# Staging wk and wq in other buffers, and a new order of the query evacuations on ScalarE and VectorE

## The edit

wk gets a staging buffer of its own where chunk 2 of x lay, and wq moves to where chunk 3 lay; wk waits for chunk 2 of the query sweep and wq for chunk 3. The ring that wk leaves is given to the transfers after wq, which thereby get other places in it. ScalarE evacuates both query banks ahead of the first split of wq, and copies v's first bank and the high part of q's first half between the two splits of wq. VectorE finishes both query banks ahead of the remainder of wq. The split of wo also waits for wk's remainder, since its place overlaps both staging buffers.

```diff
         if kind == "kv":
             slot = (c % STAGES, None)
             before = n - STAGES if n >= STAGES else None
-        elif kind == "wq":
-            slot, before = (STAGES, c), None
+        elif kind in ("wk", "wq"):
+            slot, before = (STAGES + (kind == "wq"), c), None
         else:
 
             ring = halves if n < JOB["f", 0] else halves[:4]
-            slot = ring[(n - CC - 2 * (n > JOB["wq", 0])) % len(ring)]
+            slot = ring[(n - CC - 4 * (n > JOB["wq", 0])) % len(ring)]
...
-    stage_wq = [at(f"wq_stage{i}", [P, HE], F32, B_XS + 16384 + 4096 * i) for i in range(2)]
+    stage_wk = [at(f"wk_stage{i}", [P, HE], F32, B_XS + 16384 + 4096 * i) for i in range(2)]
+    stage_wq = [at(f"wq_stage{i}", [P, HE], F32, B_XS + 24576 + 4096 * i) for i in range(2)]
...
-            if kind == "wq":
-                sp.wait_ge(conv_used, chunks_used("q", 2 + i // 2))
+            if kind in ("wk", "wq"):
+                sp.wait_ge(conv_used, chunks_used("q", 2 if kind == "wk" else 3))
...
                 act.wait_ge(conv_used, chunks_used("q", 3))
-                for kc in range(KC):
-                    act.wait_ge(lo_done[JOB["wq", kc]], 1)
+                for job in (("wk", 0), ("wk", 1), ("wq", 0), ("wq", 1)):
+                    act.wait_ge(lo_done[JOB[job]], 1)
...
         hi_q(7)
-        for n in range(JOB["wv", 0], JOB["wo", 0]):
+        for n in range(JOB["wv", 0], JOB["wq", 0]):
             split_hi(n)
         evacuate(4)
         evacuate(5)
+        split_hi(JOB["wq", 0])
         v_out(0)
         split_c(4)
+        split_hi(JOB["wq", 1])
         v_out(1)
         split_c(5)
...
         finish_conv(4)
+        finish_conv(5)
         split_lo(JOB["wq", 0])
-        finish_conv(5)
+        split_c(4)
         split_lo(JOB["wq", 1])
-        split_c(4)
         split_c(5)
```

More of the change, by code:

```diff
@@ L56 @@
 PIECES = ((0, 1), (3,), (2,))
-WHOLE = (3, 5, 7)
+WHOLE = (3,5,7)
 SPLIT = [c for c in range(CC) if c not in WHOLE]
@@ L262, in raw @@
         (i, half), _, _ = PLAN[n]
-        if kind == "wq":
-            return stage_wq[half][:]
+        if kind in ("wk", "wq"):
+            return (stage_wk if kind == "wk" else stage_wq)[half][:]
         a = stage[i][:, (half or 0) * (STAGE_COLS // 2):]
```

## The computation

```python
x = lax.conv_general_dilated(inputs, conv_w, window_strides=(1,), padding='SAME',
                             dimension_numbers=('NWC', 'WIO', 'NWC')) + conv_b
q, k, v = jnp.split(x, 3, axis=-1)
...
qh = jnp.einsum('btd,dhe->bthe', q, wq) + bq
kh = jnp.einsum('btd,dhe->bthe', k, wk) + bk
vh = jnp.einsum('btd,dhe->bthe', v, wv) + bv
scores = jnp.einsum('bqhe,bkhe->bhqk', qh * scale, kh)
scores = jnp.where(causal, scores, NEG_INF)
p = jax.nn.softmax(scores, axis=-1)
o = jnp.einsum('bhqk,bkhe->bqhe', p, vh)
```

## Baseline

| what | value |
|---|---|
| time, median of 3 runs | 245.61 us (245.38 to 245.91) |
| the profiled execution: its own time | 247.85 us |
| the profiled execution: span of the slowest core (core 0) | 246.1 us |
| spans of cores 1 to 7 | 239.2, 240.6, 242.6, 240.6, 243.6, 240.9, 241.7 us |
| TensorE busy, core 0 | 226.5 us (92% of the span) |
| VectorE busy | 187.6 us (76%) |
| ScalarE busy | 104.6 us (43%) |
| part of the chain that ended last in "DMA wq_stage<-in_wq" | 4% of the span |

### Profiler output for the unedited kernel

How to read it: one execution, slowest core, us unless ns; L and a number is a source line. 1 busy time by engine, 2 the same in 40 slices (tenths; PEclk the granted TensorE clock), 3 DMA queues, 4 the chain that set the end, 5 groups by cost and what they waited for, 6 DMA issues and landing times.

```text
span 246.1 us, 3863 instructions; the slowest of 8 cores (239.2 to 246.1 us)
## 1 busy us (share of the span) xinstructions
PE 226.5 (92%) x1442; PEld 197.9 (80%) x1442; DVE 187.6 (76%) x468; ACT 104.6 (43%) x257; POOL 9.3 (4%) x23
## 2 busy tenths in 40 slices
PE   6779999999999985989999999979999999999990
PEld 6768999898999964768787887757897989989890
DVE  2999999959779609167998998976987968548463
ACT  3344043126145346477979988948102002020000
POOL 2000000000000000000011000100000000000000
PEclk9999999999999996799999999999999999999998
DMA  6995407070835792000599444993000002020022
GB/s 155 302 306 179 153 22 256 0 234 27 198 143 173 192 301 117 0 4 0 141 269 230 136 138 123 231 246 112 0 3 0 0 11 78 0 88 0 0 85 85
DMA packets 9809, 29.14 MB, mean 118 GB/s; under 512 B 1856, under 2 KB 1856, under 8 KB 9792
## 3 DMA queue, kind: packets, MB, share of 16 engines
q1 hardware_dynamic: 9216, 26.81, 35.2%
q0 software_dynamic: 576, 2.10, 4.5%
HBM read 26.80 MB, written 2.10 MB: 117 GB/s over the span
## 4 chain that ended last, share of the span: by engine, by line
PE 55%; DVE 21%; issue 9%; ACT 7%; DMA 6%; POOL 0%; SPq 0%; POOLq 0%; DVEq 0%; ACTq 0%
PE bank L1206 12%; PE bank L1009 12%; PE bank L997 11%; PE bank L1111 7%; DMA wq_stage<-in_wq 4%; DVE scores_and_probs L737 3%; PE bank L1169 2%; PE bank L1131 2%; DVE x_tile L640 2%; PE bank L1221 2%; ACT scores_and_probs L520 2%; PE bank L1157 2%; DVE weight_stage L640 2%; DVE x_planes L640 2%; PE bank L1102 2%
## 5 line engine op out<-in xcount | busy, mean ns | idle before, releaser
L1206 PE MATMUL bank<-ffn_w,x_T 128*128 128x512 f32 (+4 forms) x288 | 53.1, 340 | 0.0
L1206 PEld LDWEIGHTS bank<-ffn_w,x_T 128*128 128x128 f32 x288 | 46.5, 188 | 4.0
L1009 PE MATMUL bank<-x_split,conv_w_kv 128*128 128x256 f32 x240 | 31.1, 287 | 4.6 <-ACT conv_w_kv L437 4.4
L1009 PEld LDWEIGHTS bank<-x_split,conv_w_kv 128*128 128x128 f32 x240 | 29.5, 191 | 6.0 <-issue 5.3
L997 PE MATMUL bank<-x_planes_whole,weight_stage 128*128 128x256 f32 x144 | 32.1, 379 | 0.0
L640 DVE TENSOR_TENSOR weight_stage<-weight_stage 128x512 f32<-128x512 f32 (+1 forms) x48 | 26.7, 557 | 5.6 <-DMA weight_stage<-in_conv_w_q 3.4
L997 PEld LDWEIGHTS bank<-x_planes_whole,weight_stage 128*128 128x128 f32 x144 | 26.9, 190 | 3.4
L520 ACT ACTIVATE scores_and_probs<-scores_and_probs,score_neg_max 128x128 f32<-128x128 f32 x64 | 24.8, 390 | 3.2 <-DVE score_neg_max L742 3.2
L737 DVE CUSTOM_DVE_ANT_0 scores_and_probs<-bank,causal_mask 128x128 f32<-128x128 f32 x64 | 14.7, 286 | 6.7 <-PE bank L1131 6.6
L1111 PE MATMUL bank<-conv_k,wk_split 128*128 128x512 f32 x48 | 14.0, 431 | 5.2 <-ACT v_heads L437 4.1
L1111 PEld LDWEIGHTS bank<-conv_k,wk_split 128*128 128x128 f32 x48 | 9.5, 205 | 8.5 <-issue 5.7
(11 more groups left out here) (102 smaller groups left out, 348.9 us busy)
## 6 DMA issues: line engine op xcount, KB each, us to landing
weight_stage<-in_conv_w_kv SPq DMA_DIRECT2D x7, 768.0 KB, 6.9
weight_stage<-in_ffn_w SPq DMA_DIRECT2D x8, 581.0 KB, 5.8
weight_stage<-in_conv_w_q SPq DMA_DIRECT2D x8, 384.0 KB, 5.1
x_raw<-in_xT SPq DMA_DIRECT2D x8, 257.0 KB, 6.1
x_tile<-in_proj_b SPq DMA_DIRECT2D x4, 512.0 KB, 7.3
x_tile<-in_x POOLq DMA_DIRECT2D x4, 512.0 KB, 6.9
out<-residual_sum SPq DMA_DIRECT2D x8, 256.0 KB, 2.2
weight_stage<-in_wv SPq DMA_DIRECT2D x2, 512.0 KB, 6.2
```

Of the source, the lines that this page charges most:

```text
L1009: last = nc.tensor.matmul(banks[ACC[e][pl // 2]][:, pl % 2 * UQ:(pl % 2 + 1) * UQ], w[:, a, pl, f * P:(f + 1) * P], xs[:, c, b, pl, :], st ...
L1206: mm = nc.tensor.matmul(ps_f[b % 2][n][:, 0:z0 - a0], x1T[:, b % 2, a, kc, :], wf[kc][c][:, a0:z0], start=(kc == 0 and i == 0), stop=(n == ...
```

## Forecast, written ahead of the run

TensorE sets the end nearly everywhere but starves ahead of the first k projection; removing 4.12 us of idle and the low clock behind it brings all cores near core 1's 239.2 us, so 239.5 us, range 237.5 to 242.3.

## On the chip

The kernel now needs 1.6% less time.

The kernel now takes 241.56 us (median of 4, 241.41 to 241.80) against 245.53 us before (median of 4, 245.38 to 245.91). The ratio is 0.9837 with a 95% interval of 0.982 to 0.9854, so it is faster by 4.0 us.

A forecast was written before the change was run, and what follows sets the result against it.

The forecast's parts named there:

- The bottleneck: Before the first k projection on core 0: TensorE idles 4.12 us, released by ScalarE's copy of v's banks, then gets clock 0.74.
- When wq arrives: Load of wq: issued right behind wk's pair (from 73.45 us), about 5 us earlier, and complete at 84 to 88 us.
- Nothing takes it back: Rest of the kernel does not swallow the gain: core 1 ended 6.9 us earlier in the same execution (239.2 against 246.1).
- The step that failed: End of the kernel: the slowest core decides; all cores near core 1's 239.2 us, some spread left, so 239.5 us.
- The reason it gave first: Loads ahead of k: wk's buffer wait goes, wq comes about 5 us earlier; ScalarE then evacuates query banks once TensorE finishes them.
- The way to a slower end: Seven transfers share the DMA engines, wv or wk lands late, ScalarE holds both query evacuations: about 247 us; slower 0.04.

## Looking back

### Why the prediction was right, and the step that failed

The main cause of the measured outcome: before, ScalarE reached the copy of v's second bank only after both halves of wq had landed and been split and both query banks had been evacuated, and TensorE's first k projection needs that copy. The second half of wq landed late on seven of eight cores, k started 4.57 us after its split began, and the slowest core idled 4.12 us and then ran close to 6 us at half the clock. With the change no core idles ahead of the k projection, the clock stays at 1.00 there, and the time fell from 245.53 to 241.56 us. On a chip with a lower granted clock, loading wq late again, in the new places and with the old order, brought back the wait on five of eight cores (up to 2.67 us), the half clock on one of them, and 1.73 us over the same kernel with the early load. The five cores of before that kept the full clock had a second, smaller wait, up to 0.93 us ahead of the first q projection for VectorE's last remainder of q; it is gone too.

- **The bottleneck.** That TensorE starves between 91 and 95 us, released by ScalarE's copy of v behind the second split of wq, is borne out by the trace after: both the gap and the low clock behind it are gone (core 0 is busy 12.08 of 13 us from 91 to 104 us, where it was 8.88).
- **When wq arrives.** The prediction had wq issued right behind wk, about 5 us earlier than before, so at about 75 us, and complete at 84 to 88 us. It was issued at 74.56 to 76.30 us, and with the new order ScalarE finds the first half there at 86.05 to 86.87 us and waits for neither half; with the early load and the old order, in a later run at the full clock, the second half had landed by 84.2 us on the earliest core and by 86.3 us on the latest. So the arrival was right, the issue up to 1.5 us later than thought: issuing wk's pair took until 76.25 us on core 7.
- **Nothing takes it back.** The forecast that the rest of the kernel would not swallow the gain was read from the spread of the cores before: core 1, where wq happened to land at 85.4 us, ended at 239.2 us. This held: all cores end at 238.6 to 239.5 us now, and from the scores to the end it takes 142.4 us in both traces.
- **The step that failed: "I expect all cores near core 1's 239.2, with some spread left, so 239.5 us".** As the longest span it was right to the digit, but the time is not a span. In the changed kernel's four executions the time was 1.9 to 2.3 us above the longest span (241.80 against 239.5, for one), and the profiled execution of before had shown the same (247.85 against 246.1 us). The forecast put this term at nothing without a reason. So the 6.1 us that it promised (245.61 - 239.5) set a span after against a median time before, and 4.0 us were measured. Spans alone promise too much as well (246.1 - 239.5, or 6.6 us), since the profiled execution of before was a long one: 247.85 us against a median of 245.61 us. How late wq lands on the unluckiest core probably changes from one execution to the next: in seven later executions of the kernel before the longest span was 242.6 to 245.8 us, on six different cores, though no trace shows the landing in them. The longest span plus about 2 us gives 241.5 us. The range, up to 242.3 us, held that, but no working stands behind its upper end, so that it reached far enough was in part luck.
- **The reason it gave first was too narrow.** It gave the early load as what removes the wait and the order as what lets ScalarE profit. The runs show them to be two cures for one delay: on one chip the whole change took 241.64 us, the order alone 241.72 us, the early load alone 242.29 us, before 245.05 us (the median without one execution of 248.07 us). The order shortens the path from the second split to the copy from 4.57 to 1.56 us, which forgives 3 us of lateness; the early load lets wq land before the 86.4 us that the old order allows.
- **The way to a slower end** (seven transfers at once, wk late, the evacuations behind it) did not come about: the second half of wk was split by 84.97 us on core 0, ahead of the first evacuation, and the DMA engines moved 326 GB/s from 85 to 91 us there.

The landing of wq was uneven before: its second half came 3.9 us after the first on core 0 (90.74 - 86.82), 1.7 us on core 1, though both were issued within 1 us. At the 274 GB/s that core 0's DMA engines moved from 85 to 91 us one such transfer of 512 KB needs 1.9 us. From 86.8 to 90.8 us they moved 1.08 MB on core 0, twice the half of wq, and all transfers issued ahead of it had landed (the last, wq's first half, by 86.82 us); so others, issued after it, took part of the bandwidth. The Trainium skill's page "DMA: Bandwidth & Descriptors" (Two DMAs through the same engine are not ordered) says that nothing orders transfers across the 16 engines; the trace agrees, with 3.9 us where strict order at that rate would give 1.9 us. Why it came out so differently from core to core stays open.

### What to carry to other kernels

Where an engine works a list in order, a wait for a transfer is paid by everything that stands behind it in the list, even by work whose operands are ready; put such ready work ahead of the wait before looking for an earlier transfer, as it cost no memory here and alone gave 3.3 of 3.4 us. Two cures for the same wait do not add up, so try each alone. Compare the cores of one execution before a change: their spread, with the event that differs between them, shows how the time answers to that event without a further run. But convert spans to times with the distance that the runs show, and take the median execution as the base and not the profiled one.

### What the runs showed that was not expected

The same kernel before took 245.1 us on one chip (the median without one execution of 248.07 us) and 248.8 us on another. In the three traces taken on the other, TensorE was granted 0.81 of its clock from 85 to 91 us while it was busy throughout, on all eight cores in one trace and on cores 0 to 3 in the two others (0.87 to 0.99 on cores 4 to 7 there), and 0.86 to 0.98 in the longer stretches of the convolution; on the first chip it was 1.00. The Trainium skill's page "TensorE: Matmul & The Clock Gate" (Seeing it yourself) tells of a peak-current limit that takes a whole die to 13/16 of the clock, 81.2%, and advises to budget for it in kernels on all cores. The 0.81 agrees with its figure; the 1.00 of the first chip with the same eight busy cores does not agree with the advice, and the measurement decides. The chip with the lower clock also had less to gain: there the early load alone gave 0.3% and the new order alone 0.5%, against 1.1% and 1.4% at the full clock. The likely reason is that TensorE came later to the point where it waits, but no trace of the kernel before was taken on that chip, and the whole change was not run on it.
